# A state-space layer and a mixture of experts on one core: first shared products moved into the scan stage

## The chip, the cores and the metric

The kernel runs on one core of a Trainium2 chip. Its engines are TensorE (PE in the profile; PEld is its loading of weights), VectorE (DVE), ScalarE (ACT), GpSimd (POOL) and SyncE (SP, which here only issues transfers). SBUF is the memory that all of them read, PSUM the one that TensorE writes its products to, HBM the one outside. Engines run their own lists of instructions in order and wait for each other by semaphores. The metric is the device time of one execution in microseconds, median of several runs.

## The reference

The input x has 8 sequences of 1024 positions of 256 values, 8192 tokens in all, in float32. Two blocks are added to it one after the other.

```python
x = x + ssm(layernorm(x))
x = x + ffn(layernorm(x))

# ssm: for each sequence, channel d and state n
dt = soft_clamp(softplus(x @ W_dt.T + b_dt), 0.001, 0.1, 0.5)
dA = exp(soft_clamp(dt * A, -8, 8, 0.5))
h  = h * dA + (dt * x) * B            # 1024 steps, one after another
h  = where(t % 10 == 0, h * min(20 / norm(h), 1), h)
y  = sum_n(h * C) + D_param * x

# ffn: 15 experts, three of them per token, and a shared network of width 512
logits = xt @ gate_w.T;  weights = softmax of the three largest, normalised
y  = sum over the three: weight * (gelu(g) * xh * mult) @ fc2.T + bias, with xh, g = xt @ fc1.T + b
ys = (gelu(gs) * xs * s_mult) @ s_fc2.T + s_fc2_b, with xs, gs = xt @ s_fc1.T + s_fc1_b
```

`layernorm` takes mean and variance over the 256 values of a token.

## The kernel before

Tokens go in 16 groups of 512 (four tiles of 128), two groups to a sequence. There are four stages with a barrier between them.

The first stage loads a group, normalises it, stores x + D_param * norm to `x_skip` in HBM, and writes for all 16 groups the transposed norm and the raw step size dt to two arenas in SBUF, 256 channels (two halves, k) by 8192 tokens each.

The scan stage takes 64 units, one for each sequence b and state n, 8 units to a sequence (a batch). For a unit ScalarE makes the decay factors of the two channel halves, a tanh to SBUF (`tanh_z`) and an exp from there to PSUM (`decay(k)`, four banks). GpSimd fills one of three state buffers with two products of 128x1024 (L591). VectorE runs a scan over each half (L670), which multiplies by the decay and adds in place:

```python
h = state[j % STATES][:, k, :]
dve.tensor_tensor_scan(h, decay(k), h, 0.0, ALU.mult, ALU.add).then_inc(scanned, 1)
```

TensorE turns the scanned state back in five steps through two banks; VectorE multiplies three of them (five tiles of 256) by C and adds them to `y_acc` (L680), ScalarE scales the other two (three tiles) into `scaled`, and TensorE adds these up over the eight units of a batch in PSUM by products with the identity (`sum_y`, L625 and L630), from where VectorE takes them once per batch (`take_sum`). Squares of every tenth state are added by GpSimd (L579) and checked against a bound; if it is exceeded, another path, which did not run here, does the scan with the norm.

The third stage works on the 16 groups in four slots each, 64 slots, one for 128 of the 512 columns of the shared network. For a group: load, layer norm (VectorE's statistics, GpSimd's roots, ScalarE's normalisation), transposes, logits, the choice of three experts, ranks of the choices and their placing in tables, all in fixed slots after `turn_slot(g)`; and in each slot `fc1(q)`, the gate half and the x half of the first shared product, four matmuls of 512 columns that TensorE runs in two passes each, ScalarE's gelu and VectorE's `glu`. `fc2` makes the second product in two parts per group, `add_out` adds it to x. Beside that the experts' weights are loaded and scaled.

The fourth stage runs 208 tiles of the experts and adds their outputs. The change leaves it as it is.

The order on each engine is that of the written loops: one loop over units or slots per engine, and each instruction waits for the counts named in its `wait_ge`.

Of the kernel before, what the change touches and what calls it, by code (L numbers as in the profile page):

```python
# [32 lines left out]
def model_kernel(nc, x, W_dt_t, b_dt, W_bc_t, A_log, D_param, gate_t, fc1_t, fc1_b, mult_t, fc2_t,  # L33
# [26 lines left out]

    bc_rows = nc.dram_tensor("bc_rows", (2 * N, TOK), F32, kind="Internal").ap()
    choice_out = nc.dram_tensor("choice_out", (TOK * SLOTS + XT * P, D), F32, kind="Internal").ap()

    with ExitStack() as ctx:
# [73 lines left out]
        GN = GT * P  # L138
        with ExitStack() as part:
# [9 lines left out]
            weights_part = ExitStack()  # L149

            def sb(name, shape, dt=F32):
                return weights_part.enter_context(nc.sbuf_tensor(name, shape, dt))

            wdt = sb("wdt", [P, KD, D])
            wbc = sb("wbc", [P, KD, 2 * N])
            dbc = sb("dbc", [P, D])
            bdt = sb("bdt", [P, KD])
            one_col = sb("one_col", [P, 1])
            load_part = ExitStack()

            def sb(name, shape, dt=F32):
                return load_part.enter_context(nc.sbuf_tensor(name, shape, dt))

            CH = GT * P
            xin = [sb(f"xin{c}", [P, GT, D]) for c in range(4)]
            xn = [sb(f"xn{s}", [P, GT, D]) for s in range(2)]
            dx = [sb(f"dx{s}", [P, GT, D]) for s in range(2)]
            stats = [sb(f"stats{s}", [P, GT, 6]) for s in range(2)]
            meanvar = [sb(f"meanvar{s}", [P, GT, 2]) for s in range(2)]
            rstd = [sb(f"rstd{s}", [P, GT]) for s in range(2)]  # L170
            minus_mean = [sb(f"minus_mean{s}", [P, GT]) for s in range(2)]
            off = [sb(f"off{s}", [P, GT]) for s in range(2)]
            mag = [sb(f"mag{s}", [P, KD, CH]) for s in range(2)]
            bc = [sb(f"bc{c}", [2 * N, CH]) for c in range(4)]
            bc_kept, bc_sent = sem("bc_kept"), sems("bc_sent", 4)
            mean_turned, off_made = sem("mean_turned"), sem("off_made")

            c_loaded = sem("c_loaded")
            c_made = sem("c_made")
            c_a = sem("c_a")  # L180
            x_loaded, skip_stored = sems("x_loaded", 4), sems("skip_stored", 4)
            projected, mag_made, e_made, l_made, pos_made, sp_made, c_turned, c_kept = [sem(n) for n in (
                "projected", "mag_made", "e_made", "l_made", "pos_made", "sp_made", "c_turned", "c_kept")]
            (stats_made, aggregated, eps_added, rstd_made, xn_made, xn_turned, xT_written, dx_made,
             skip_made) = [sem(n) for n in (
                 "stats_made", "aggregated", "eps_added", "rstd_made", "xn_made", "xn_turned", "xT_written", "dx_made",
                 "skip_made")]

            with nc.Block() as block:
                @block.sync  # L190
                def _(sp):
                    sp.dma_start(wdt[:], W_dt_t.rearrange("(k p) e -> p k e", p=P)).then_inc(c_loaded, 16)
                    sp.dma_start(wbc[:], W_bc_t.rearrange("(k p) n -> p k n", p=P)).then_inc(c_loaded, 16)
                    sp.dma_start(dbc[:], D_param.partition_broadcast(P)).then_inc(c_loaded, 16)
                    with nc.allow_non_contiguous_dma(reason="small constants, once"):
                        sp.dma_start(bdt[:], b_dt.rearrange("(k p) -> p k", p=P)).then_inc(c_loaded, 16)
                    sp.dma_start(a_neg[:], A_log.rearrange("(k p) n -> p k n", p=P)).then_inc(c_loaded, 16)

                    def load(g, c):
                        sp.dma_start(xin[c][:], group_rows(x_rows, g)).then_inc(x_loaded[c], 16)  # L200

                    for c in range(4):
                        load(c, c)

                    def store_bc(j, c):
                        sp.wait_ge(bc_kept, j + 1)
                        sp.dma_start(bc_rows[:, ds(j * CH, CH)], bc[c][:]).then_inc(bc_sent[c], 16)

                    def step(it, c, g):
                        if not isinstance(g, int) or g > 3:  # L210
                            store_bc(g - 4, c)
                        sp.wait_ge(skip_made, g + 1)
                        sp.dma_start(group_rows(x_skip, g), xin[c][:]).then_inc(skip_stored[c], 16)
                        sp.wait_ge(skip_stored[c], (g - c) * 4 + 16)
                        if not isinstance(g, int) or g + 4 < GROUPS:
                            load(g + 4, c)
                    for g in range(GROUPS):
                        step(g // 4, g % 4, g)
                    for j in range(GROUPS - 4, GROUPS):
                        store_bc(j, j % 4)  # L220
# [4 lines left out]
                def _(pool):  # L225
# [41 lines left out]
                    def step(it, c, g):  # L267
                        if g + 1 < GROUPS:
                            rstds(g + 1, (g + 1) % 2)
# [1656 lines left out]
```

## Time and profile before

| | us |
|---|---|
| median of 3 runs (1759.91 to 1762.81) | 1761.89 |
| the profiled execution | 1759.98 |
| its span, first to last instruction | 1758.4 |

| stage | from, us | to, us |
|---|---|---|
| first | 0 | 147.9 |
| scan | 147.9 | 604.1 |
| routing and shared network | 604.1 | 1098.0 |
| experts | 1098.0 | 1758.4 |

In a table by stage a row names the stretch and its length, then the busy time of PE, PEld, DVE, ACT and POOL with the number of instructions in brackets, then the granted TensorE clock (1.00 is 2.4 GHz, 0.50 is 1.2), the busy share of the 16 DMA engines and GB/s. In a table by line a row has the line, the engine and the operation, what is written and read (buffer numbers left out; `bank` is PSUM, `arena_x`, `arena_dt`, `state`, `xin` and so on lie in SBUF), the shape, and the count; then busy us in total and mean ns of one, then idle time before them and what ended it. A timeline row has start and duration in us.

### The profile page before, as it was taken

How to read it: one execution, taken by the hardware profiler on the slowest of the kernel's cores; microseconds unless marked ns; L12 is line 12 of the kernel's file. 1: busy time of each engine (PE TensorE's matmuls, PEld its weight loads, DVE VectorE, ACT ScalarE, POOL GpSimd, SP SyncE). 2: the span in 40 equal slices, each digit the busy share in tenths (PEclk: the TensorE clock that was granted, in tenths of full speed). 3: DMA queues.
4: the chain of work that ended last, by engine and by line, in shares of the span. 5: the costliest groups of instructions: out<-in, count | busy, mean ns of one | idle time of the engine just before them, and what ended most of it. 6: DMA issues, size and time to landing. Idle time of an engine off the chain costs nothing. (4 is left out here: it accounts for less than half of the span.)

```text
span 1758.4 us, 25217 instructions
## 1 busy us (share of the span) xinstructions
PE 1504.8 (86%) x6120; PEld 953.5 (54%) x6120; DVE 1150.1 (65%) x2349; ACT 855.0 (49%) x1467; POOL 991.3 (56%) x835
## 2 busy tenths in 40 slices
PE   6893677776766569999999998899999999999995
PEld 3342444544544346666666666466666666666663
DVE  5664999999999654646465556345666666666665
ACT  6887989899898521221121211333434333333332
POOL 6896887888788332212121110566666666666662
PEclk9996888889799879999999999899999999999998
DMA  3333233233333154442121131323444545445454
GB/s 141 137 113 134 85 120 122 107 98 129 121 120 108 60 170 151 151 139 73 66 78 60 49 127 64 123 88 135 160 165 154 172 148 176 149 154 170 153 170 145
DMA packets 74193, 219.11 MB, mean 125 GB/s; under 512 B 14544, under 2 KB 15568, under 8 KB 73936
## 3 DMA queue, kind: packets, MB, share of 16 engines
q1 hardware_dynamic: 49840, 145.29, 24.5%
q0 software_dynamic: 19968, 54.55, 9.0%
q10 hardware_dynamic: 4256, 17.71, 3.0%
q8 instruction: 60, 0.98, 0.2%
q14 instruction: 69, 0.57, 0.1%
HBM read 147.78 MB, written 69.73 MB: 124 GB/s over the span
## 5 line engine op out<-in xcount | busy, mean ns | idle before, releaser
L1753 PE MATMUL bank<-arena_dt,xgT 128*128 x832 | 393.7, 596 | 0.1
L591 POOL TENSOR_TENSOR state<-arena_x,b_all 128x1024 f32<-128x1024 f32 x128 | 301.6, 2367 | 66.9 <-issue 64.4
L615 PE MATMUL bank<-ident,state 128*128 128x128 f32 x1024 | 202.3, 332 | 148.4 <-ACT scaled L528 71.2
L1718 POOL DMA_INDIRECT choice_out<-ye,ids x208 | 205.7, 989 | 163.7 <-DVE ye L1853 160.4
L670 DVE TENSOR_TENSOR_SCAN state<-bank,state 128x1024 f32<-128x1024 f32 x128 | 291.5, 2278 | 5.0 <-POOL state L591 4.9
L1225 POOL TENSOR_TENSOR b<-b,choice_no 128x768 f32<-128x768 f32 x32 | 68.1, 2127 | 349.8 <-DVE b L1487 349.8
L615 PEld LDWEIGHTS bank<-ident,state 128*128 128x128 f32 x1024 | 157.2, 211 | 199.4 <-DVE state L670 112.4
L1839 DVE TENSOR_TENSOR hid<-bank,arena_x 128x512 f32<-128x512 f32 x208 | 143.8, 691 | 183.3 <-PE bank L1753 183.3
L1709 POOL DMA_INDIRECT xg<-x_norm,tokens x208 | 202.3, 973 | 70.6 <-issue 60.9
L1819 ACT ACTIVATE gluT<-bank 128x256 f32<-128x256 f32 x208 | 79.7, 383 | 321.8 <-PE bank L1762 314.1
L1770 PE MATMUL bank<-arena_x,gluT 128*128 x832 | 213.9, 380 | 0.0
L1753 PEld LDWEIGHTS bank<-arena_dt,xgT 128*128 128x128 f32 x832 | 142.7, 191 | 100.7 <-issue 100.6
L1362 ACT ACTIVATE sgel<-bank,sb 128x512 f32<-128x512 f32 x64 | 44.0, 687 | 285.3 <-PE bank L1281 279.8
L519 ACT ACTIVATE bank<-tanh_z 128x1024 f32<-128x1024 f32 x128 | 131.7, 1029 | 39.3 <-DVE state L670 37.6
L680 DVE SCALAR_TENSOR_TENSOR y_acc<-bank,c_tok,y_acc 128x256 f32<-128x256 f32 x320 | 134.4, 469 | 23.7 <-PE bank L615 23.4
L1770 PEld LDWEIGHTS bank<-arena_x,gluT 128*128 128x128 f32 x832 | 141.9, 190 | 10.7
L1853 DVE TENSOR_TENSOR ye<-bank,b 128x256 f32<-128x256 f32 x208 | 88.3, 424 | 84.0 <-PE bank L1770 83.3
L513 ACT ACTIVATE tanh_z<-arena_dt,a_neg 128x1024 f32<-128x1024 f32 x128 | 139.4, 1138 | 0.1
L1281 PE MATMUL bank<-xnT,sw 128*128 128x512 f32 x256 | 124.4, 609 | 6.3 <-issue 6.3
L1286 PE MATMUL bank<-xnT,sw 128*128 128x512 f32 x256 | 120.8, 594 | 0.7 <-DVE sglu L1505 0.7
L1762 PEld LDWEIGHTS bank<-ident,glu 128*128 128x128 f32 x416 | 58.4, 141 | 110.6 <-issue 106.1
L1505 DVE SCALAR_TENSOR_TENSOR sglu<-bank,sb,sgel 128x512 f32<-128x512 f32 x64 | 47.7, 745 | 104.6 <-PE bank L1286 104.6
(197 smaller groups left out, 2356.4 us busy)
## 6 DMA issues: line engine op xcount, KB each, us to landing
b_all<-bc_rows SPq DMA_DIRECT2D x64, 512.0 KB, 3.7
y_in<-choice_out SPq DMA_DIRECT2D x32, 768.0 KB, 5.0
xin<-in_x SPq DMA_DIRECT2D x16, 512.0 KB, 3.5
x_skip<-xin SPq DMA_DIRECT2D x16, 512.0 KB, 2.6
y_acc<-x_skip SPq DMA_DIRECT2D x8, 1024.0 KB, 6.7
x_mid<-y_acc SPq DMA_DIRECT2D x8, 1024.0 KB, 6.5
arena_x<-x_mid SPq DMA_DIRECT2D x16, 512.0 KB, 4.4
xm<-x_mid SPq DMA_DIRECT2D x16, 512.0 KB, 3.3
```

What stands on the lines that cost most here:

```text
L513: last = act.activation(tanh_z[:, k, :], dtT4[:, k, b, :], ACT.Tanh, scale=a_neg[:, k, n:n + 1])
L519: act.activation(decay(k), tanh_z[:, k, :], ACT.Exp, scale=DA_HALF / SHARP).then_inc(decay_made, 1)
L591: pool.tensor_tensor(state[j % STATES][:, :, here], gT[:, :, b, here], b_all[j % BUFS][:, here].unsqueeze(1).to_broadcast([P, KD, TH]), AL ...
L615: last = pe.transpose(bank[:, TURN + (BY_PE * j + q) % 2, i * D + k * P:i * D + (k + 1) * P], state[j % STATES][:, k, t // GT * CH + t % G ...
L670: dve.tensor_tensor_scan(h, decay(k), h, 0.0, ALU.mult, ALU.add).then_inc(scanned, 1)
L680: last = dve.scalar_tensor_tensor(y_acc[b % 2][:, t, :], bank[:, TURN + (BY_PE * j + q) % 2, i * D:(i + 1) * D], c_tok[:, b * TB + t, n:n ...
L1281: last = pe.matmul(bank[:, 2 * (q % 2), :], sw1[:, k, FS + i * P:FS + (i + 1) * P], xT_j[:, k, :], start=(k == 0), stop=(k == KD - 1))
L1709: pool.indirect_dma_start(out=xg[c][:], out_offset=None, in_=x_norm, in_offset=bass.IndirectOffsetOnAxis(ap=tokens[:, j:j + 1], axis=0))\
L1718: pool.indirect_dma_start(out=choice_out, out_offset=bass.IndirectOffsetOnAxis(ap=ids[:, j:j + 1], axis=0), in_=ye[c][:], in_offset=None). ...
L1753: last = pe.matmul(bank[:, 2 + s, :], xgT[s][:, k, :], w1[:, k, ds(e_no * (2 * F), 2 * F)], start=(k == 0), stop=(k == KD - 1))
L1770: last = pe.matmul(bank[:, 6 + s, 0:D], gluT[s][:, k, :], w2[:, k, ds(e_no * D, D)], start=(k == 0), stop=(k == F // P - 1))
L1839: dve.tensor_tensor(hid[s][:], bank[:, 2 + s, :], b1[:, ds(e_no * (2 * F), 2 * F)], ALU.add).then_inc(hid_made, 1)
```

## The change

The first stage takes the groups in the order 8 to 15, 0 to 7 and keeps only half of the arenas. The first eight groups' transposed norm and step size are stored in HBM (`park`) and loaded back batch by batch (`load_batch`) when the scan stage has used up one of the first four batches. In the half that comes free the scan stage has new buffers.

In the scan stage the decay factors are made in place in SBUF: tanh and exp both write `z`, two buffers in `arena_x`, and the scan reads `z`. The four banks so freed, and the two of the sums, hold the early work. `sum_y` and `take_sum` go; GpSimd adds the three scaled tiles of a unit to `y_acc` in one addition of 768 columns (`add_scaled`), three units behind its products. From unit 10 on, groups 0 to 12 get their second layer norm, transposes and logits, and from unit 12 on one slot per unit of the first shared product: the gate half after TensorE's second turning step, the x half after its fourth; ScalarE evicts the gate half, VectorE the x half with its bias, and SyncE stores both to `hid_rows`, 512 KB per slot.

In the third stage the loop goes over groups, with three steps of run-out. Per step four slots are loaded from `hid_rows` into a ring of four, ScalarE makes the gelu in place, VectorE multiplies slots 0 and 2, GpSimd 1 and 3; GpSimd also adds the bias `sb2` and scales the experts' second weights, which VectorE did. Groups 13 to 15 (`LATE`) are still normalised, turned and multiplied here, one slot per step from step 2 on, by way of HBM as well. The other path of the scan gets its own first stage again.

```diff
+    KEEP, EARLY = 4, 13
...
+                        def park(j):
+                            sp.wait_ge(xT_written, j + 1)
+                            sp.wait_ge(sp_made, j + 1)
...
+                            sp.dma_start(x_parked[:, :, at], xs[:, :, at]).then_inc(parked[j % 2], 16)
+                            sp.dma_start(dt_parked[:, :, at], dts[:, :, at]).then_inc(parked[j % 2], 16)
...
-            def decay(k):
-                return bank[:, 2 * k:2 * k + 2, :].rearrange("p b t -> p (b t)")
+            z = [in_arena(arena_x, free_x, KD * T).rearrange("p (k t) -> p k t", k=KD) for _ in range(2)]
...
                     def exps(j, k):
-                        act.activation(decay(k), tanh_z[:, k, :], ACT.Exp, scale=DA_HALF / SHARP).then_inc(decay_made, 1)
+                        act.activation(z[j % 2][:, k, :], z[j % 2][:, k, :], ACT.Exp, scale=DA_HALF / SHARP)\
+                           .then_inc(decay_made, 1)
...
+                    def add_scaled(j):
...
+                        pool.wait_ge(y_scaled, BY_ACT * (j + 1))
+                        wait(pool, y_pooled, j)
+                        onto = y_acc[b % ACCS][:].rearrange("p t d -> p (t d)")[:, 4 * D:7 * D]
+                        pool.tensor_tensor(onto, onto, scaled[j % 2][:], ALU.add).then_inc(y_pooled, 1)
...
                         turn(j, 0)
                         turn(j, 1)
-                        if j > 0:
-                            sum_y(j - 1)
+                        for q in slot_at(j):
+                            fc1(q, 0, gate_done, gate_kept)
                         turn(j, 2)
                         turn(j, 3)
+                        for q in slot_at(j):
+                            fc1(q, 1, x_done, x_kept)
                         turn(j, 4)
...
                         h = state[j % STATES][:, k, :]
-                        dve.tensor_tensor_scan(h, decay(k), h, 0.0, ALU.mult, ALU.add).then_inc(scanned, 1)
+                        dve.tensor_tensor_scan(h, z[j % 2][:, k, :], h, 0.0, ALU.mult, ALU.add).then_inc(scanned, 1)
...
+                    def keep_x(q):
...
+                        dve.tensor_scalar(hid[q % HIDS][:, 1, :], bank[:, XS, :], sbx[:, i:i + 1], None, ALU.add)\
+                           .then_inc(x_kept, 1)
...
+                    def load_hid(q):
+                        ring_free(sp, q)
...
+                        sp.dma_start(hid[q % HIDS], hid_rows[q]).then_inc(hid_loaded[q % HIDS], 16)
...
+                    for s in range(SLOTS_ALL):
+                        for n in late_at(s, 1):
+                            turn(n)
+                        for e in fc1_at(s):
+                            fc1(e)
...
+                            place(s - 3, 0)
+                            place(s - 3, 1)
+                        if 0 <= s - 1 < GROUPS:
+                            fc2(s - 1, 0)
+                        if s < GROUPS:
+                            rank(s)
+                        if 0 <= s - 1 < GROUPS:
+                            fc2(s - 1, 1)
```

The order of VectorE in the scan stage, at a batch's end: L670 is the scan (named here by its form), L680 the addition to `y_acc`, L659 the check, L689 `take_sum`.

```order
L670 SCALAR_TENSOR_TENSOR state<-bank,state 128x1024
L680 SCALAR_TENSOR_TENSOR y_acc<-bank,c_tok,y_acc 128x256 x4
L670 SCALAR_TENSOR_TENSOR state<-bank,state 128x1024
L680 SCALAR_TENSOR_TENSOR y_acc<-bank,c_tok,y_acc 128x256
L659 SCALAR_TENSOR_TENSOR in_bounds<-bank,in_bounds 128x103
L689 TENSOR_TENSOR y_acc<-y_acc,bank 128x512
L689 TENSOR_TENSOR y_acc<-y_acc,bank 128x256
```

And now, in a batch that has early work: L830 is the scan, L840 the addition, L861 `keep_x`, L850 and L854 the statistics of a group, L867 the copy of its logits (every third buffer of `y_acc`, and `hid`, lie in `arena_dt`).

```order
L830 SCALAR_TENSOR_TENSOR state<-arena_x,state 128x1024
L840 SCALAR_TENSOR_TENSOR arena_dt<-bank,c_tok,arena_dt 128x256
L861 TENSOR_SCALAR arena_dt<-bank,sbx 128x512
L850 BN_STATS stats<-y_acc 128x6 x4
L854 BN_AGGR meanvar_1<-stats 128x2 x4
L830 SCALAR_TENSOR_TENSOR state<-arena_x,state 128x1024
L840 SCALAR_TENSOR_TENSOR arena_dt<-bank,c_tok,arena_dt 128x256 x4
L830 SCALAR_TENSOR_TENSOR state<-arena_x,state 128x1024
L840 SCALAR_TENSOR_TENSOR arena_dt<-bank,c_tok,arena_dt 128x256
L861 TENSOR_SCALAR arena_dt<-bank,sbx 128x512
L867 COPY arena_dt<-bank 128x4x15
```

The scan reads `arena_x`, where `z` lies, instead of `bank`; an eviction stands behind the second scan of each unit, and a group's statistics and logits follow it once in four units.

GpSimd in the scan stage before: L591 fills a state, L579 adds squares, L572 multiplies the next batch's input by its step size.

```order
L591 TENSOR_TENSOR state<-arena_x,b_all 128x2x512 x2
L579 TENSOR_TENSOR state_sq<-state_sq,sq_one 128x206
L572 TENSOR_TENSOR arena_x<-arena_x,arena_dt 128x1024
L591 TENSOR_TENSOR state<-arena_x,b_all 128x2x512 x2
L579 TENSOR_TENSOR state_sq<-state_sq,sq_one 128x206
```

And now, with L722, L688 and L681 for these three, L710 for `add_scaled`, L694 to L701 for a group's roots.

```order
L722 TENSOR_TENSOR state<-arena_x,b_all 128x2x512 x2
L710 TENSOR_TENSOR y_acc<-y_acc,scaled 128x768
L688 TENSOR_TENSOR state_sq<-state_sq,sq_one 128x206
L694 TENSOR_SCALAR rstd_1<-meanvar_1 128x4
L696 TENSOR_SCALAR minus_mean<-meanvar_1 128x4
L697 TENSOR_TENSOR rstd_1<-rstd_1,minus_half 128x4
L701 TENSOR_TENSOR off_1<-minus_mean,rstd_1 128x4
L722 TENSOR_TENSOR state<-arena_x,b_all 128x2x512 x2
```

The addition of the scaled tiles stands between a unit's products and its squares, and roots stand behind them once in four units.

TensorE in the third stage, one group before: L1281 and L1286 are the two halves of the first shared product, L1295 the second, L1248 the logits, L1271 the placing, L1239 the transposes, L1256 to L1261 the ranks.

```order
L1295 MATMUL bank<-sw,sglu 128x256 x8
L1248 MATMUL bank<-gate,xnT 128x15 x8
L1281 MATMUL bank<-xnT,sw 128x512 x2
L1286 MATMUL bank<-xnT,sw 128x512 x2
L1281 MATMUL bank<-xnT,sw 128x512 x2
L1286 MATMUL bank<-xnT,sw 128x512 x2
L1271 MATMUL bank<-b 120x128 x6
L1281 MATMUL bank<-xnT,sw 128x512 x2
L1286 MATMUL bank<-xnT,sw 128x512 x2
L1295 MATMUL bank<-sw,sglu 128x256 x8
L1271 MATMUL bank<-b 120x128 x6
L1239 MATMUL bank<-ident,arena_x 128x128 x8
```

And one step now: L1702 places, L1731 is the second product, L1687 to L1692 rank, L1721 is the first product of a late slot.

```order
L1702 MATMUL bank<-b 120x128 x12
L1731 MATMUL bank<-sw,sglu 128x256 x8
L1687 MATMUL bank<-ones,seen 15x1
L1690 MATMUL bank<-arena_x 128x60
L1692 MATMUL bank<-seen,ones 128x60
L1731 MATMUL bank<-sw,sglu 128x256 x8
```

Four slots of the first product stood between the parts of the second; now the placing of one group, the second product of another and the ranks of a third follow each other.

## Rows read from the trace of the kernel before

**Rows 1.** Busy time by stage: length, then each engine's.
```profile
0.00:147.90 147.90, 114.65 (x384) 52.23 (x384) 82.73 (x192) 112.44 (x166) 114.49 (x110) 0.98 0.34 120
147.90:604.10 456.20, 309.36 (x1312) 214.10 (x1312) 420.68 (x476) 400.00 (x529) 367.29 (x199) 0.86 0.32 109
604.10:1098.00 493.90, 448.62 (x1928) 298.31 (x1928) 267.15 (x863) 95.68 (x148) 101.28 (x109) 0.96 0.30 105
1098.00:1758.40 660.40, 632.17 (x2496) 388.87 (x2496) 379.51 (x819) 246.88 (x625) 408.29 (x417) 0.98 0.45 151
```

**Rows 2.** Costliest groups of VectorE in the scan stage.
```profile
L670 DVE TENSOR_TENSOR_SCAN state<-bank,state 128x1024 f32<-128x1024 f32 x128 | 291.5, 2278 | 5.0 <-POOL state L591 4.9
L680 DVE SCALAR_TENSOR_TENSOR y_acc<-bank,c_tok,y_acc 128x256 f32<-128x256 f32 x320 | 134.4, 469 | 23.7 <-PE bank L615 23.4
```

**Rows 3.** Groups of GpSimd in the scan stage.
```profile
L591 POOL TENSOR_TENSOR state<-arena_x,b_all 128x1024 f32<-128x1024 f32 x128 | 301.6, 2367 | 66.9 <-issue 64.4 <-DVE arena_x L664 1.2 <-POOL arena_x L572 1.2
L572 POOL TENSOR_TENSOR arena_x<-arena_x,arena_dt 128x1024 f32<-128x1024 f32 x15 | 35.5, 2366 | 6.5 <-ACT arena_dt L504 6.4
L579 POOL TENSOR_TENSOR state_sq<-state_sq,sq_one 128x206 f32<-128x206 f32 x56 | 35.0, 624 | 9.9 <-ACT sq_one L543 9.9
```

**Rows 4.** One line each: duration ns, min/median/max, first and last start.
```profile
L670 DVE TENSOR_TENSOR_SCAN state<-bank,state x128: 2265/2277/2291, 161.6 to 593.9; 128x1024 f32<-128x1024 f32 x128
L591 POOL TENSOR_TENSOR state<-arena_x,b_all x128: 2340/2368/2387, 156.8 to 583.4; 128x1024 f32<-128x1024 f32 x128
```

**Rows 5.** Timeline of GpSimd and VectorE in the first stage: start, duration.
```profile
119.38 2.37 POOL L256 TENSOR_TENSOR xin<-xin,dx 128x1024 f32<-128x1024 f32 x1
120.12 2.71 DVE L300 TENSOR_TENSOR dx<-xn,dbc 128x1024 f32<-128x1024 f32 x1
121.71 3.34 POOL L263 TENSOR_TENSOR arena_dt<-arena_dt,mag 128x1024 f32<-128x1024 f32 x1
```

**Rows 6.** The same in the third stage.
```profile
859.19 0.90 DVE L1491 TENSOR_TENSOR b<-b,column 128x720 f32<-128x720 f32 x1
859.36 4.00 POOL L1225 TENSOR_TENSOR b<-b,choice_no 128x768 f32<-128x768 f32 x1 [6.26 <-DVE b L1487]
860.01 2.02 DVE L1523 TENSOR_TENSOR arena_x<-arena_x,wmul 128x1792 f32<-128x1792 f32 x1
```

**Rows 7.** Timeline of GpSimd, first and last instruction of one group's roots.
```profile
863.44 0.23 POOL L1183 TENSOR_SCALAR rstdb<-meanvarb 128x4 f32<-128x4 f32 x1
865.12 0.20 POOL L1191 TENSOR_TENSOR offb<-minus_meanb,rstdb 128x4 f32<-128x4 f32 x1
```

**Rows 8.** Timeline of TensorE in the third stage.
```profile
719.94 0.20 PE L1256 MATMUL bank<-ones,seen 128*15 128x1 f32 x2
720.56 1.94 PE L1281 MATMUL bank<-xnT,sw 128*128 128x512 f32 x4
724.05 3.62 PE L1295 MATMUL bank<-sw,sglu 128*128 128x256 f32 x16
745.16 1.54 PE L1271 MATMUL bank<-b 128*120 128x128 f32 x12
```

**Rows 9.** Timeline of VectorE in the third stage.
```profile
735.52 0.41 DVE L1428 MAX8 best<-arena_dt 128x8 f32<-128x16 f32 x4
738.36 0.80 DVE L1457 TENSOR_TENSOR seen<-seen,arena_x 128x15 f32<-128x15 f32 x4
745.37 0.69 DVE L1517 TENSOR_TENSOR xm<-xm,bank 128x512 f32<-128x512 f32 x1 [1.02 <-PE bank L1295]
1084.18 0.24 DVE L1545 COPY arena_x<-bank 120x80 f32<-120x80 f32 x1
```

**Rows 10.** Timeline of SyncE's issues at the third stage's start.
```profile
609.92 2.85 SPq L1137 DMA_DIRECT2D arena_x<-x_mid  x4
619.01 2.90 SPq L1159 DMA_DIRECT2D sb<-in_s_fc_b  x1
```

**Rows 11.** The page: bytes moved in 40 slices of the span.
```profile
GB/s 141 137 113 134 85 120 122 107 98 129 121 120 108 60 170 151 151 139 73 66 78 60 49 127 64 123 88 135 160 165 154 172 148 176 149 154 170 153 170 145
```

More of the change, by code:

```diff
@@ L164, in model_kernel @@
[L164 to L172, printed above, removed]
@@ L543, in square, with keep_gate, normalise, copy_xnT @@
                         act.activation(onto[:], state[j % STATES][:, :, 0:T:SEG], ACT.Square).then_inc(sq_taken, 1)
+                    def keep_gate(q):
+                        act.wait_ge(gate_done, q + 1)
+                        wait(act, hid_stored[q % HIDS], 16 * (q // HIDS))
+                        act.activation(hid[q % HIDS][:, 0, :], bank[:, GATE, :], ACT.Copy).then_inc(gate_kept, 1)
+                    def normalise(g):
+                        act.wait_ge(off_made, g + 1)
+                        wait(act, xn2_turned, g - 1)
+                        wait(act, xn2_stored[g % 2], 16 * (g // 2))
+                        for i in range(GT):
+                            last = act.activation(xn2[g % 2][:, i, :], y_acc[g // 2 % ACCS][:, g % 2 * GT + i, :], ACT.Identity,
+                                                  bias=off[g % 2][:, i:i + 1], scale=rstd[g % 2][:, i:i + 1])
+                        last.then_inc(xn2_made, 1)
+                    def copy_xnT(g):
+                        act.wait_ge(xn2_turned, g + 1)
+                        wait(act, x_done, KS * (g - 1))
+                        wait(act, logits_done, g - 1)
+                        act.activation(xnT[g % 2], bank[:, XN_TURN:XN_TURN + KD, :], ACT.Copy).then_inc(xnT_made, 1)
                     clamp_dt(0)
@@ L988, in model_kernel @@
+                early_part.close()
+                end_phase()
         with ExitStack() as part:
@@ new lines, in _ @@
+                    pool.tensor_tensor(sw2[:], sw2[:], smul[:].unsqueeze(2).to_broadcast([P, KS, D]), ALU.mult)\
+                        .then_inc(s_scaled, 1)
+                    rstds(0)
+                    for s in range(SLOTS_ALL):
+                        if s < GROUPS:
+                            glu(KS * s + 1)
+                            glu(KS * s + 3)
+                            add_bias(s)
+                        if 0 <= s - 2 < GROUPS:
+                            numbers(s - 2)
+                        for n in late_at(s, 0):
+                            if n > 0:
+                                rstds(n)
+                        if 0 <= s - 9 < 4:
+                            pool.wait_ge(w2_loaded, 16 * (1 + W2N))
+                            scale_w2(s - 9)
@@ new lines, in fc1 @@
+                    def fc1(e):
+                        n, i = e // KS, e % KS
+                        pe.wait_ge(xnT_made, n + 1)
+                        for h, bank_no, done, kept in ((FS, 0, gate_done, gate_kept), (0, 1, x_done, x_kept)):
+                            wait(pe, kept, e)
+                            for k in range(KD):
+                                last = pe.matmul(bank[:, bank_no, :], sw1[:, k, h + i * P:h + (i + 1) * P],
+                                                 xnT[:, k, :], start=(k == 0), stop=(k == KD - 1))
+                            last.then_inc(done, 1)
@@ new lines, in _ @@
+                    act.dma_start(wmul[:], mult_t.rearrange("(k p) e -> p k e", p=P)).then_inc(w2_loaded, 16)
+                    for s in range(GROUPS):
+                        gelu(KS * s)
+                        gelu(KS * s + 1)
+                        gelu(KS * s + 2)
+                        for e in fc1_at(s):
+                            keep_fc1(e)
+                        for n in late_at(s, 1):
+                            copy_xnT(n)
+                        gelu(KS * s + 3)
+                        for n in late_at(s, 0):
+                            normalise(n)
+                        if 1 <= s <= W2N:
+                            at = ds((s - 1) * W2P, W2P)
```

1376 lines of the change are left out of this document (838 added, 538 removed).

## The prediction

> **What bounds the kernel now.** I read the busy times by stage first [rows 1]. The profiled execution took 1760.0 us, 1.6 more than its span, in four stages: the first to 147.9, the scan stage 456.2 long, routing and the shared network 493.9, the experts 660.4. The change leaves the experts alone (TensorE busy 632.2 of 660.4). In the scan stage VectorE is busy 420.7 us, ScalarE 400.0, GpSimd 367.3, TensorE 309.4: VectorE bounds it, ScalarE is close. In the third stage TensorE is busy 448.6 of 493.9 and VectorE 267.2: TensorE bounds it.
>
> Next the groups of the scan stage [rows 2, 3]: 291.5 us of VectorE are 128 scans, and 301.6 us of GpSimd are the 128 products that fill the scans' states. Then the spread of these two [rows 4]: scans took 2.27 to 2.29 us and products 2.34 to 2.39, all 128 of each alike, though they run at the same time. Neither feels the other. The scan reads one operand from PSUM (bank) and one from SBUF (state).
>
> Where VectorE reads two operands from SBUF while GpSimd works, it looks otherwise. dx<-xn,dbc [rows 5] starts at 120.12 under a GpSimd addition that ends at 121.75, and takes 2.71 us, to 122.83; the GpSimd addition recorded from 121.71 takes 3.34 where the one before it took 2.37: it begins in earnest when dx is over. Undisturbed, dx would be the 1.1 us that lie between 121.75 and 122.83. At 859.36 a GpSimd product [rows 6] takes 4.00 us: a comparison (L1491) and a scaling (L1523) of VectorE, both with two SBUF operands, end at 860.09 and 862.03, and 1.33 us later the product is done. So in these rows the two engines take turns, instruction by instruction, and a waiting VectorE gets its turn between two GpSimd instructions.
>
> **The scan stage after.** The edit that decides is small: the decay factors go from PSUM (bank) to SBUF (z), so that a scan reads z and state, two SBUF operands. No row shows such a scan beside GpSimd. If it takes turns as the rows of L300 and L1523 do, the stage lasts as long as the scans and GpSimd's instructions together; VectorE's additions and evictions, with one SBUF operand, still lie beside GpSimd's. The Trainium skill says so outright (SBUF — State Buffer, Who interferes with whom): a VectorE instruction with two SBUF inputs contends with a GpSimd instruction that reads SBUF, by an exclusive lock held for the whole instruction. The trace agrees for L300 and L1523.
>
> The sum:
> - scans, 291.5 [rows 2];
> - GpSimd as before, 301.6 + 35.5 + 35.0 = 372.1 [rows 3];
> - new on GpSimd, 64 additions of scaled blocks of 768 columns. The rows give 624 ns for 206 columns and 2367 for 1024 [rows 3], a line of 2.13 ns per column, so 1.82 us each, 116.6. Bounds: 1.33 us, what 768 columns took after the wait in [rows 6], 85; and 2.37, the whole 1024, 151;
> - new on GpSimd, roots for 13 groups, 863.44 to 865.32, 1.9 each [rows 7], 24;
> - together 804. Before the first product and behind the last scan I leave 9 + 8 us as now;
> - time in which neither has its turn: between 0 and 60; I take 20, less than the 35.5 by which the stage of before exceeds its busiest engine [rows 1]. Two new waits can make it. ScalarE's normalise of a group waits for GpSimd's roots, which stand one unit further on in GpSimd's order, and behind it on ScalarE wait the next unit's tanh and exp. And TensorE's first transposes wait for the gate, the first product's weights and its biases, three loads that SyncE issues behind six others; behind them wait the first additions of VectorE, while GpSimd still has three states to fill.
>
> That is 841 against 456.2: **+385**, some 12.9 us for each of the 64 units. The rest of the edits hide in it. ScalarE's evictions, normalisations and copies, VectorE's 52 evictions of 512 columns (about 0.69 each, as L1517 [rows 9]), the measures and TensorE's 52 early slots (3.49 each by [rows 8], TensorE now busy 4.8 per unit) all fit: ScalarE has 400.0 / 64 = 6.3 us a unit now, VectorE 6.6, and none of the two gets more than 2 a unit on average. Without that cover, that is without the turns, they are what the first rival prices. TensorE's summing of the scaled blocks and VectorE's take of the sums go, off the path. SyncE gains one store of 512 KB per slot and two loads of 1 MB per parked batch; at 12.9 us a unit the stage moves fewer bytes per us than the expert stage does now.
>
> **The first stage.** Groups are taken as 8 to 15, then 0 to 7, and SyncE parks the first eight in HBM, two stores each, behind the store of bc and before a wait for a later event of GpSimd (add_log of four groups back precedes add_skip). The issues fall in time in which SyncE waits. 16 issues at 0.71, the mean of the four loads at 609.92 [rows 10], would be 11 if all were late. I take 2, bounds 0 and 11.
>
> **The third stage after.** For groups 0 to 12 no first product is made; gate and x halves come back from HBM, four slots of 512 KB per step. A step of the new loop runs from the counts that VectorE reads for group s-1 to the same for group s:
> - TensorE places group s-3, 2 x 1.54; second product 3.62; ranks, 719.94 to 720.56, 0.62; second product 3.62 [rows 8]: 10.9;
> - VectorE adds the second half, 0.69, keeps a placing, about 0.3, finds the best three, chooses and multiplies a glu, 735.52 to 739.16, 3.64 (a glu stands in that stretch too), and begins the rows, about 0.5 [rows 9]: 5.1.
>
> 16.0 in a ring, and half a microsecond for turns with GpSimd (two glu, a bias and two products a step): **16.5**, for 13 steps 214. The late groups' first products, 3.49 a step, lie in VectorE's 5.1. Before the steps: SyncE now issues four loads of hid, constants and weights ahead of x2, so 609.92 to 621.9 as in [rows 10], then a load and a measure, to about 628: 24. The first three steps have half the work: 27 with VectorE alone, and the last three 28. The tables from 1084.18 to the stage's end stay, 13.8 [rows 9, 1]. Sum 307 against 493.9: **-187**.
>
> The bytes bound it from the other side. A step moves 2.1 MB of hid, 1.05 of x_mid, 1.0 of expert weights and 0.5 of late slots, 4.6 MB. The highest slice of the page is 176 GB/s [rows 11], at which a step takes 26 us; by the busy share, 0.45 at 151 GB/s in the expert stage [rows 1], sixteen full engines would move 336, 13.8 us. I take the ring's 16.5, nearer to the share, since a slice shows what was asked and not what could be moved. Bounds of the step: 14 and 21, so 182 to 273 for 13, and the stage 275 to 366.
>
> **Sum.** 1760.0 + 385 - 187 + 2 = 1960; the median of the runs lies 1.9 over the profiled execution, so **1962**. Its own range: scan stage +333 (the additions at 85, nothing idle) to +459 (at 151, 60 idle), third stage -219 to -128, first 0 to 11: 1876 to 2104.
>
> **Rivals.**
> 1. A scan with two SBUF operands does not take turns, or hardly. For it: rows 4 show a scan and GpSimd untouched by each other, and a scan needs 2.2 ns per column, twice what dx needs, so it may leave room. Against: every long VectorE instruction with two SBUF operands that met GpSimd's shows the wait. Then GpSimd bounds the stage with 372 + 117 + 24 = 513, ScalarE and VectorE not far under it; with 30 idle and the 17 at the ends 560, +104: 1762 + 104 - 187 + 2 = **1681**, faster. The sign turns where scans and GpSimd overlap by more than about 200 us of the scans' 291.5.
> 2. Scan and GpSimd share half: a scan in turn holds GpSimd up for half of its time. 146 us less than the forecast: **1816**, still slower.
> 3. GpSimd keeps its turn until it waits for something. In [rows 5] it does not. Then VectorE stands through four GpSimd instructions and their overlap with TensorE's turns is lost; I price it at one more addition and half a product, 3 us a unit, 64 units, +192: **2154**.
> 4. The third stage is bound by its transfers at the 26 us above: 13 x 9.5 = 124 more, **2086**. For it, no slice so far moved more than 176; against, the busy share.
>
> **How the numbers follow.** Forecast 0.72, rival 1 0.13, rival 2 0.05, rival 3 0.04, rival 4 0.06. The range from 1810 to 2110 leaves out rival 1, rival 3 and the edges of the forecast, some 0.2. A measurement here can tell 0.2% from no change, 3.5 us. Only rival 1 is faster: 0.13; within 0.2% falls next to nothing, 0.01; slower 0.86.
>
> **What would show it.** Right: scans of about 4 to 4.6 us on average where they were 2.28, or GpSimd products stretched beyond 2.4 by the same sum; scans and GpSimd together as long as the stage, near 840; the third stage near 310 with steps of 16 to 17 and TensorE waiting for VectorE's seen. Wrong: scans that stay at 2.28 and products at 2.37 while both run (rival 1); a stage over 1000 us (rival 3); ScalarE's gelu waiting for loads of hid, and steps of over 20 us (rival 4); a first stage longer than 159.

## The result: 1915 us, slower by 8.7%, and the profile after

The changed kernel takes 1915.32 us (median of 4, 1911.73 to 1915.78) against 1761.95; the ratio is 1.0868, interval 1.0849 to 1.0887. The forecast was 1962, with its own range from 1876 to 2104. The profiled execution has a span of 1913.9 us. By stage, with the columns of [rows 1] (length, then TensorE, weight loads, VectorE, ScalarE, GpSimd, granted clock, DMA share, GB/s):

```profile
0.00:150.40 150.40, 113.89 (x384) 52.00 (x384) 83.73 (x192) 112.63 (x165) 113.06 (x110) 0.98 0.48 174
150.40:910.60 760.20, 468.21 (x1784) 297.86 (x1784) 590.47 (x629) 460.68 (x646) 744.52 (x316) 0.75 0.36 122
910.60:1253.90 343.30, 246.67 (x1200) 199.03 (x1200) 251.61 (x692) 71.06 (x107) 167.88 (x110) 0.87 0.66 229
1253.90:1913.90 660.00, 632.17 (x2496) 388.89 (x2496) 379.80 (x819) 247.45 (x625) 408.49 (x417) 0.98 0.45 151
```

Against [rows 1]: first stage +2.5, scan stage +304.0, third -150.6, experts -0.4, together +155.5. GpSimd is busy 744.5 of the scan stage's 760.2 us, where it was busy 367.3 of 456.2.

The durations of one line each (min/median/max in ns), which answer to [rows 4]:

```profile
L830 DVE TENSOR_TENSOR_SCAN state<-arena_x,state x128: 2272/3401/4383, 164.2 to 898.7; 128x1024 f32<-128x1024 f32 x128
L722 POOL TENSOR_TENSOR state<-arena_x,b_all x128: 2328/2362/4376, 159.4 to 889.0; 128x1024 f32<-128x1024 f32 x128
L688 POOL TENSOR_TENSOR state_sq<-state_sq,sq_one x56: 609/2600/2627, 191.6 to 903.7; 128x206 f32<-128x206 f32 x56
```

Before, all 128 products lay within 47 ns of each other. Now a GpSimd instruction has two lengths that differ by 2.0 us, whatever its size: 2.36 or 4.37 for a product, 0.61 or 2.61 for a square. Their timeline (start, duration) tells why. First GpSimd's, then VectorE's, of the same 8 us:

```profile
187.83 3.81 POOL L710 TENSOR_TENSOR y_acc<-y_acc,scaled 128x768 f32<-128x768 f32 x1
191.59 2.61 POOL L688 TENSOR_TENSOR state_sq<-state_sq,sq_one 128x206 f32<-128x206 f32 x1
194.16 2.35 POOL L722 TENSOR_TENSOR state<-arena_x,b_all 128x1024 f32<-128x1024 f32 x1
```

```profile
187.19 2.83 DVE L830 TENSOR_TENSOR_SCAN state<-arena_x,state 128x1024 f32<-128x1024 f32 x1
189.94 0.45 DVE L840 SCALAR_TENSOR_TENSOR y_acc<-bank,c_tok,y_acc 128x256 f32<-128x256 f32 x1
190.32 3.47 DVE L830 TENSOR_TENSOR_SCAN state<-arena_x,state 128x1024 f32<-128x1024 f32 x1
193.71 1.63 DVE L840 SCALAR_TENSOR_TENSOR y_acc<-bank,c_tok,y_acc 128x256 f32<-128x256 f32 x4
```

The addition L710 begins at 187.83 under a scan that ends at 190.02, and takes 3.81 instead of 1.80: it does its work from about 189.8 to 191.6. The next scan begins at 190.32, finds the addition at work, and ends at 193.79, 2.15 us after it; the square L688 is recorded from 191.59 and takes 2.61 instead of 0.61. Both engines record their wait as busy time. VectorE's addition between the two scans (L840, one operand in PSUM) takes its usual 0.45 beside GpSimd's. In the records of the stage 115 GpSimd instructions are longer by 1.8 to 2.1 us than the shortest of their line, and 13 more, the short last step of a group's roots, by 1.35 (one by 1.07) against the 0.20 of the same step in [rows 7]: 247.5 us in all, and 128 instructions for 128 scans. So GpSimd's own work is 744.5 - 247.5 = 497.

### The profile page after: what moved, and what is told of

It reads as the page before. It is cut to its first block and busy times, and to the rows that moved or that the text cites. A ratio compares the mean times of both kernels' runs of the same rounds, so it can differ in the third digit from the quotient of the medians.

```text
span 1913.9 us, 25136 instructions
## 1 busy us (share of the span) xinstructions
PE 1460.9 (76%) x5864; PEld 937.8 (49%) x5864; DVE 1305.6 (68%) x2331; ACT 891.8 (47%) x1543; POOL 1433.9 (75%) x953
## 5 line engine op out<-in xcount | busy, mean ns | idle before, releaser
L830 DVE TENSOR_TENSOR_SCAN state<-arena_x,state 128x1024 f32<-128x1024 f32 x128 | 407.8, 3187 | 40.3 <-POOL state L722 40.1
L722 POOL TENSOR_TENSOR state<-arena_x,b_all 128x1024 f32<-128x1024 f32 x128 | 416.8, 3276 | 2.4 <-DVE arena_x L824 1.2
L770 PE MATMUL bank<-arena_x,arena_dt 128*128 128x512 f32 x416 | 239.6, 706 | 0.0
L840 DVE SCALAR_TENSOR_TENSOR y_acc<-bank,c_tok,y_acc 128x256 f32<-128x256 f32 x240 | 100.7, 466 | 88.7 <-PE bank L753 88.7
L2190 PEld LDWEIGHTS bank<-arena_x,gluT 128*128 128x128 f32 x832 | 141.9, 190 | 10.7
L606 ACT ACTIVATE scaled<-bank,c_tok 128x256 f32<-128x256 f32 x192 | 76.6, 469 | 139.6 <-PE bank L753 139.6
L591 ACT ACTIVATE arena_x<-arena_dt,a_neg 128x1024 f32<-128x1024 f32 x128 | 139.4, 1139 | 0.0
L596 ACT ACTIVATE arena_x<-arena_x 128x1024 f32<-128x1024 f32 x128 | 134.5, 1052 | 0.0
L770 PEld LDWEIGHTS bank<-arena_x,arena_dt 128*128 128x128 f32 x416 | 87.7, 234 | 66.8 <-issue 66.8
L1731 PE MATMUL bank<-sw,sglu 128*128 128x256 f32 x512 | 117.8, 384 | 0.0
L2227 ACT ACTIVATE act_g<-hid 128x256 f32<-128x256 f32 x208 | 86.6, 416 | 54.4 <-DVE hid L2259 54.4
```

What stands on the lines that cost most here:

```text
L591: act.activation(z[j % 2][:, k, :], dtT4[:, k, b % KEEP, :], ACT.Tanh, scale=a_neg[:, k, n:n + 1]).then_inc(tanh_made, 1)
L596: act.activation(z[j % 2][:, k, :], z[j % 2][:, k, :], ACT.Exp, scale=DA_HALF / SHARP)\
L722: pool.tensor_tensor(state[j % STATES][:, :, here], gT4[:, :, b % KEEP, here], b_all[j % BUFS][:, here].unsqueeze(1).to_broadcast([P, KD, ...
L770: last = pe.matmul(bank[:, (GATE, XS)[h], :], sw1[:, k, (FS, 0)[h] + i * P:(FS, 0)[h] + (i + 1) * P], xnT[g % 2][:, k, :], start=(k == 0), ...
L830: dve.tensor_tensor_scan(h, z[j % 2][:, k, :], h, 0.0, ALU.mult, ALU.add).then_inc(scanned, 1)
L1731: last = pe.matmul(bank[:, (6, 2)[p], i * D:(i + 1) * D], sglu[j % 2][:, k, (2 * p + i) * P:(2 * p + i + 1) * P], sw2[:, k, :], start=(k = ...
```

## The experiments

All times are medians; "scan" and "third" are the lengths of these stages in the profiled execution, taken at the same borders. One execution can lie some way from the median: that of e3 took 1772.0 us, 12 more, that of e9 1714.7, 13 more, that of e11 1735.0, 5 less; the others lie within 4.

| run | us | ratio to before (95%) | scan | third |
|---|---|---|---|---|
| before | 1759 to 1762 | 1 | 456 | 494 |
| the change | 1915.3 | 1.0868 (1.0849 to 1.0887) | 760 | 343 |
| e1 | 1937.9 | 1.1016 (1.0998 to 1.1034) | 637 | 496 |
| e2 | 1795.2 | 1.0208 (1.0191 to 1.0225) | 642 | 343 |
| e3 | 1760.4 | 1.0018 (0.9991 to 1.0045) | 618 | 345 |
| e4 | 1829.7 | 1.0412 (1.0393 to 1.0430) | 676 | 342 |
| e5 | 1762.4 | 1.0017 (1.0000 to 1.0033) | 605 | 344 |
| e6 | 1905.6 | 1.0834 (1.0813 to 1.0855) | 760 | 335 |
| e7 | 1884.2 | 1.0705 (1.0686 to 1.0723) | 760 | 314 |
| e8 | 1749.5 | 0.9940 (0.9927 to 0.9953) | 595 | 347 |
| e9 | 1701.5 | 0.9666 (0.9652 to 0.9680) | 563 | 342 |
| e10 | 1756.5 | 0.9989 (0.9968 to 1.0011) | 595 | 352 |
| e11 | 1740.1 | 0.9886 (0.9867 to 0.9904) | 592 | 334 |

**e1, the decay factors' move alone, on the kernel before** (to make room, `b_all` has two buffers instead of three).

```diff
-act.activation(decay(k), tanh_z[:, k, :], ACT.Exp, ...)
+act.activation(z[j % 2][:, k, :], z[j % 2][:, k, :], ACT.Exp, ...)
-dve.tensor_tensor_scan(h, decay(k), h, 0.0, ...)
+dve.tensor_tensor_scan(h, z[j % 2][:, k, :], h, 0.0, ...)
```

> The kernel before, with one edit of the change alone: the decay factors stand in SBUF (z, two buffers) and the scan reads them there; to make room b_all has two buffers where it had three. Turns theory (a scan with two SBUF operands and a GpSimd instruction exclude each other; in the changed kernel's trace 115 GpSimd instructions of the scan stage are longer by 2.0 us each): GpSimd's 367 us of work plus 128 scans at 2.0 is 623, with some 15 at the ends a stage of about 640 against 456, so 1762 + 185 = 1947 (1920 to 1985), and GpSimd hardly idle in the stage. Rival (the stage grew because of the added work: the additions, roots, evictions and early slots, and the place of the decay factors matters little): 1762, within 20 us.

Measured 1937.9, the scan stage 636.7. The stage by engine, and GpSimd's products:

```profile
145.80:782.50 636.70, 390.87 (x1312) 255.68 (x1312) 495.82 (x476) 400.14 (x529) 615.70 (x199) 0.66 0.23 78
...
L588 POOL TENSOR_TENSOR state<-arena_x,b_all x128: 2335/4350/4372, 154.8 to 761.4; 128x1024 f32<-128x1024 f32 x128
```

GpSimd is busy 615.7 us with the same 199 instructions that took 367.3 before [rows 1]: +248, about 2.0 for each scan. The rival is out: the place of the decay factors alone costs 180 us in this stage, with nothing else added.

**e2 and e3, the decay factors back to PSUM, half and all.** e2 puts those of channel half 0 into banks 2 and 3. e3 puts all into banks 2 to 5; it then transposes the normalised blocks in the two banks of the turned states, and makes logits and norms in the bank of the x halves.

```diff
-act.activation(z[j % 2][:, k, :], z[j % 2][:, k, :], ACT.Exp, ...)
+act.activation(decay(j, k), z[j % 2][:, k, :], ACT.Exp, ...)     # e2: bank for k = 0, z for k = 1
+act.activation(decay(k), z[j % 2][:, k, :], ACT.Exp, ...)        # e3: bank for both
```

> The changed kernel with the decay factors of half the scans (channel half 0) written to PSUM and read there; the other half stays in SBUF. Turns theory: 64 scans instead of 128 hold GpSimd up, 64 x 2.0 = 128 us less, the scan stage 760 - 128 = 632 as long as GpSimd bounds it, up to 650 if other engines come into it: 1915 - 119 = 1796 (1780 to 1815). The scans from PSUM last 2.28 us each, those from SBUF are the only ones longer. Rival (added work makes the stage long): 1915, within 20 us.

> The changed kernel with all decay factors in PSUM again, as the kernel before has them, and everything else of the change kept. To make room the normalised blocks are transposed through the two banks of the turned states, and the logits and norms share the bank of the x halves. Turns theory: no scan holds GpSimd up, its own 497 us and about 16 at the ends are the least, 513; ScalarE (461 of work) and VectorE come close to it, so 8.2 to 9.0 us for each of the 64 units, 525 to 576, and in all 1915 - 760 + 525 to 576 = 1680 to 1731, faster than both kernels. Rival (added work): about 1900, no less than 1850.

e2 took 1795.2, stage 641.7, as the turns theory has it. In this one kernel the two sorts of scan stand side by side (first two rows); in e3 neither scan nor product feels the other (last two):

```profile
L836 DVE TENSOR_TENSOR_SCAN state<-bank,state x64: 2255/2280/2292, 162.0 to 775.9; 128x1024 f32<-128x1024 f32 x64
L836 DVE TENSOR_TENSOR_SCAN state<-arena_x,state x64: 2278/2592/4431, 164.2 to 779.7; 128x1024 f32<-128x1024 f32 x64
```

```profile
L840 DVE TENSOR_TENSOR_SCAN state<-bank,state x128: 2255/2280/2292, 161.5 to 754.8; 128x1024 f32<-128x1024 f32 x128
L726 POOL TENSOR_TENSOR state<-arena_x,b_all x128: 2329/2358/2382, 156.7 to 742.6; 128x1024 f32<-128x1024 f32 x128
```

The added lengths of GpSimd's instructions, summed over the records, are 247 us with 128 scans in SBUF, 130 with 64, and 7 with none. But e3 took 1760.4, not the 1680 to 1731 expected. Its stage is 618 us, though GpSimd is busy for only 503 of it:

```profile
147.70:765.90 618.20, 464.64 (x1784) 290.29 (x1784) 478.24 (x629) 461.35 (x646) 502.78 (x316) 0.81 0.45 150
```

So the second half of the holds was worth 35 us by the medians, and not 128: without them something else bounds the stage near 600.

**e4, the additions of the scaled blocks cut to 4 columns.**

```diff
-pool.tensor_tensor(onto, onto, scaled[j % 2][:], ALU.add)
+pool.tensor_tensor(onto[:, 0:4], onto[:, 0:4], scaled[j % 2][:, 0:4], ALU.add)
```

> The changed kernel; GpSimd's additions of the scaled blocks cover 4 columns of 768, so most of that sum is left out. Turns theory, GpSimd being the bound: the stage loses the additions' own time, 64 x (1.80 - 0.2) = 102 us, and the 64 x 2 scans still hold GpSimd up for 2.0 us each: 1915 - 102 = 1813 (1800 to 1830). If the additions met scans that would otherwise have met nothing, up to 28 us more goes (14 of the 64 were held up): 1785. Rival (TensorE, busy 468 us of the stage at a granted clock of 0.75, or ScalarE sets the stage): under 30 us less, 1885 or more.

Measured 1829.7, 86 less, at the upper edge of the turns theory's range; the rival is out. GpSimd's busy time fell by 120 (744.5 to 624.6), more than the additions' 102, but the stage by 84 only: GpSimd now stands idle for 52 of 676. That it bounds the changed kernel's stage holds; that the next bound lies close below it shows here too.

**e5, e8 and e9: what bounds the stage without holds.** e5 and e8 move TensorE's work of a unit in e3 about, and let ScalarE instead of VectorE keep the logits.

```diff
 # TensorE, one unit j; "turn" transposes states
-# e3: turn 0, turn 1, logits or norms, gate half, turn 2, turn 3, x half, turn 4
+# e5: turn 0, turn 1, gate half, turn 2, turn 3, turn 4, logits or norms, x half
+# e8: turn 0, turn 1, gate half, turn 2, turn 3, x half, turn 4, logits or norms
```

> The changed kernel with all decay factors in PSUM as in the run before it of that kind, and another order around the first product: TensorE makes the logits, the norms and the x half behind the last turned states of a unit (before: logits and norms ahead of the first product, the x half ahead of the last turn), logits and norms lie in the gate's bank, ScalarE keeps the logits, and VectorE keeps an x half one unit later. In the run before it no instruction of GpSimd was held up, yet a unit took 9.2 us and one in four 12 to 16, VectorE waiting for TensorE's logits and turns. If that order is the cause: units of 7.9 to 8.8 us, the scan stage 510 to 565 instead of 618, in all 1650 to 1710. Rival (ScalarE's 461 us of work, or TensorE at a granted clock of 0.81, sets the stage): no less than 1740.

> As the run e5, all decay factors in PSUM, but TensorE makes the x half of the first product ahead of the last turn again, in the time in which it waits for ScalarE's scaling, and the logits and norms stay behind the last turn. Theory: without the holds the scan stage is bound by TensorE's chain of a unit (turns, first product, a wait for ScalarE's scaling, the last turn), which stood in series in e5 (605 us) and had the logits in it in e3 (618). With both out of the way about 8.2 to 8.8 us a unit, a stage of 540 to 580, in all 1690 to 1735. Rival (the stage stays at 600 to 620 whatever TensorE's order, as ScalarE, VectorE and GpSimd at 8 us of work a unit each miss one another): 1745 to 1765.

> As the run e8, with the first product summed over one half of the channels only, so the other half of that sum is left out: two matmuls fewer for each half of a slot, 52 x 4 x 0.47 us = 98 us of TensorE at full clock, more at the lower one. TensorE's chain theory: 40 to 100 us less than e8. Rival (ScalarE, VectorE and GpSimd set the stage): within 20 us of e8.

e5 missed: 605 us of stage where 510 to 565 were expected, and a median no better than e3's. e8's 1749.5 lies in the rival's range, its stage of 595 just under it. e9's median lies 48 us under e8's, which is the lower end of the chain theory's 40 to 100; the two profiled executions differ by 38, of which 32 lie in the scan stage. So neither theory has it alone. The stages by engine, e8 and e9:

```profile
147.80:743.00 595.20, 438.90 (x1784) 277.55 (x1784) 475.43 (x616) 459.94 (x659) 503.14 (x316) 0.82 0.46 156
```

```profile
147.90:711.20 563.30, 385.34 (x1576) 257.36 (x1576) 475.38 (x616) 458.00 (x659) 502.05 (x316) 0.73 0.48 165
```

A stretch of e3 shows the chain: VectorE's two waits in a unit with a group's logits (first its rows, then TensorE's).

```profile
543.12 0.22 DVE L877 COPY arena_dt<-bank 128x60 f32<-128x60 f32 x1 [2.35 <-PE bank L785]
543.25 2.28 DVE L840 TENSOR_TENSOR_SCAN state<-bank,state 128x1024 f32<-128x1024 f32 x1
550.21 0.48 DVE L850 SCALAR_TENSOR_TENSOR arena_dt<-bank,c_tok,arena_dt 128x256 f32<-128x256 f32 x1 [4.68 <-PE bank L759]
```

```profile
539.64 3.44 PE L785 MATMUL bank<-sgate,arena_x 128*128 128x15 f32 x16
542.92 3.76 PE L776 MATMUL bank<-arena_x,arena_dt 128*128 128x512 f32 x4
546.47 1.49 PE L759 MATMUL bank<-ident,state 128*128 128x128 f32 x6
```

The four matmuls of a half slot take 3.76 us here, where the granted clock is 0.58 (540 to 550 us), near the lower of its two levels, and 1.94 in [rows 8]; the turned states that VectorE adds stand behind them. In e9 TensorE's busy time in the stage fell by 54 us and not by 98, at a granted clock of 0.73 against 0.82. Repeats of one kernel differ along with the clock too: e3 took 1752.8 us at a mean clock of 0.906 and 1776.6 at 0.896, e9 1697.1 at 0.891 and 1714.7 at 0.873, while the change's four runs lie within 4 us at 0.867 to 0.868. Which of the two follows the other is not shown.

No engine is busy for more than 85% of e8's stage. Its first twelve units, ahead of the early slots, take 6.9 us each on average where the kernel before takes 6.6, and the later ones 9.5 where that takes 6.9. What is shown: the time goes into the units with early work, and TensorE's early product is part of the bound (e9). How the rest divides among TensorE's order, its clock, and three engines with 7.2 to 7.9 us of work in a unit of 9.3 stays open.

**e6, e7, e10 and e11: the third stage.** e6 loads half of each first product; e7 cuts GpSimd's bias and w2 scaling to 4 columns; e10 (on e8) gives the bias to TensorE and the scaling to ScalarE; e11 (on e8) gives the scaling alone to ScalarE, and lets TensorE start turns before the first product's weights are there.

```diff
-sp.dma_start(hid[q % HIDS], hid_rows[q])                                  # e6
+sp.dma_start(hid[q % HIDS][:, 0, :], hid_rows[q, :, 0, :])
-pool.tensor_tensor(xm[j % 2][:], xm[j % 2][:], sb2 ..., ALU.add)          # e7: 4 columns; e10: none
+pe.matmul(bank[...], ones[0:1, :], sb2[0:1, :], start=False, stop=True)   # e10
-pool.tensor_tensor(rows_k, rows_k, wmul ..., ALU.mult)                    # e7: 4 columns; e10, e11: none
+act.activation(w2_e, w2_e, ACT.Copy, scale=wmul[:, k, e:e + 1])           # e10, e11: 30 of them
-pe.wait_ge(s_loaded, 48)                                                  # e11: moved to the first slot
```

> The changed kernel; the third stage loads only the gate half of each first product, 256 KB instead of 512, and multiplies it by itself, so the x halves are left out. Loads theory (the third stage, 343 us where 307 was forecast, waits for its transfers: ScalarE stood 136 us for these loads): the 13 steps fall from 18.2 to 16.5 us or less and the start shortens, 25 to 40 us less in all, 1875 to 1890. Turns theory (VectorE's instructions with two SBUF operands last 70 us longer than undisturbed in this stage, beside GpSimd's biases, scalings and glu): the step stays, 1905 to 1920.

> The changed kernel; in the third stage GpSimd's additions of the bias (16 of 2.4 us) and its scalings of w2 (4 of 3.4) cover 4 columns each, so bias and scaling are left out for the rest. Turns theory: about half of VectorE's 70 us of lengthening goes and the step falls by 1 to 2 us, 15 to 35 us less, 1880 to 1900. Loads theory: 1905 to 1920.

> As the run e8, and in the third stage GpSimd neither adds the bias (TensorE adds it as one more matmul with a row of ones) nor scales w2 (ScalarE does, 30 copies with a scale): nothing is left out. Turns theory of the third stage: the 29 us that e7 gave by leaving these two out are given here too, less a few for the added matmuls: 15 to 32 us less than e8. Rival (TensorE's and ScalarE's added work takes their place): within 8 us of e8.

> As the run e8, with ScalarE scaling w2 (30 copies with a scale) instead of GpSimd, the bias left on GpSimd as in e8, and TensorE waiting for the first product's weights before the first slot only, no longer before its first transposes; nothing is left out. From e10: its third stage was bound by TensorE, 128 one-row matmuls of 0.35 us for the bias. Without these, turns theory: four of GpSimd's long instructions (3.4 us each) no longer hold VectorE up, 4 to 10 us less than e8, and 0 to 5 more at the start of the scan stage: 1735 to 1746. Rival (ScalarE's copies delay the gelu, and the start is hidden): within 3 us of e8.

e6: 1905.6, the stage 8 us shorter. e7: 1884.2, the stage 29 us shorter; the 13 steps average 16.15 us there, 17.78 in e6 and 18.15 in the change. So the stage waits for turns between VectorE and GpSimd first and for its loads little, although ScalarE stood 136 us for these. The changed kernel's rows of VectorE and GpSimd:

```profile
1144.11 2.34 DVE L1878 COPY all_best<-best 128x12 f32<-128x12 f32 x1
1146.36 0.16 DVE L1879 CAST best_f<-best_at 128x12 f32<-128x12 uint32 x1
1146.55 1.11 DVE L1884 SCALAR_TENSOR_TENSOR choice_no<-best_f,choice_all 128x12 f32<-128x12 f32 x1
```

```profile
1142.81 3.60 POOL L1618 TENSOR_TENSOR arena_x<-arena_x,wmul 128x2048 f32<-128x2048 f32 x1
1146.38 1.26 POOL L1604 TENSOR_TENSOR sglu<-hidr 128x512 f32<-128x512 f32 x1
```

```profile
ACT hidr L1796 <- DMA hidr<-hid_rows: 136.5, 39, 8.1
```

A copy of 12 columns waits 2.2 us for the end of GpSimd's scaling, and a product of 12 columns 0.9 us for GpSimd's glu. Not every short instruction does so; the searches for the largest, which read one SBUF operand too, all keep their length, though more than half of them begin beside a GpSimd instruction:

```profile
L1878 DVE COPY all_best<-best x16: 172/172/2337, 939.9 to 1199.8; 128x12 f32<-128x12 f32 x16
L1869 DVE MAX8 best<-arena_dt x64: 144/158/171, 938.8 to 1198.9; 128x8 f32<-128x16 f32 x64
```

e10 missed: 1756.5, 7 more than e8, within the rival's 8. Its third stage by engine, 100 us from the middle of it, and two groups of TensorE there (busy us, mean ns of one), the second product and the added matmuls:

```profile
742.50:1094.40 351.90, 285.59 (x1328) 205.40 (x1328) 222.34 (x692) 83.60 (x137) 120.47 (x90) 0.91 0.64 223
850.00:950.00 100.00, 95.41 (x452) 65.80 (x450) 70.60 (x205) 31.00 (x53) 41.05 (x27) 1.00 0.77 269
```

```profile
L1723 PE MATMUL bank<-sw,sglu 128*128 128x256 f32 x512 | 126.0, 389 | 0.0
L1726 PE MATMUL bank<-sb,ones 1*128 1x256 f32 x128 | 44.4, 426 | 0.0
```

VectorE and GpSimd are relieved (222 and 120 us where the change has 252 and 168), but the one-row matmuls take 44 us and TensorE becomes the bound: it is busy for 95 of the 100 us in the middle, and most steps are an even 18.4 us. e11, without them, took 1740.1, 9.4 less than e8 and within its 1735 to 1746. It leaves nothing out and is 1.1% faster than the kernel before: 0.9886 (0.9867 to 0.9904).

## Why the prediction was right, and which terms were off

**Right: what decides.** The decay factors' move to SBUF makes scans and GpSimd take turns, the scan stage grows by more than the third gives back, and rival 1 falls (e1, and the two sorts of scan in e2). Rival 2, sharing by halves, falls too: a hold is 2.0 of a scan's 2.28 us. Rival 3 falls: VectorE gets its turn after one GpSimd instruction, as in the timeline above. The sign that was named, scans of 4 to 4.6 us on average, came in part: they average 3.19, since 116 us of waiting stand in VectorE's records of them and 247 in GpSimd's. The Trainium skill's rule (SBUF — State Buffer, Who interferes with whom), a lock held for the whole instruction, agrees with the rows but for 0.27 us of each scan.

**The scan stage: 841 forecast, 760 measured.** The scans' term, 291.5, was mis-sized: they hold GpSimd for 247.5, 2.0 each for 115 and 1.35 for most of the other 13, -44. GpSimd's own work was put at 372.1 + 116.6 + 24 = 513 and is 497, -16. This is in part a matter of counting: the three groups of 372.1 are 367.3 of busy time in [rows 1], and in e3, without holds, the same 316 instructions are busy for 503. Ends and idle time, 37, came to 760.2 - 744.5 = 15.7, -21: of the two new waits named, neither made GpSimd stand, though ScalarE's normalising did wait 134 us in all for the roots.

**The third stage: 307 forecast, 343.3 measured.** To the third group's counts it took 70 us, not 51, +19. Of these, 4 lie ahead of the first measure (28, not 24). The rest lies in the first three steps: there the four products of the hot rows took 4.8 and 4.2 us in two of the four groups met there, where they take 0.8 undisturbed, and ScalarE's gelu stood 7 us for a load in each of three; the shares are not separated. The 13 steps took 236, 18.15 each, not 16.5, +22. The end took 37 where 28 + 13.8 were put, -5. The mis-sized term of the steps is the "half a microsecond for turns with GpSimd". If each of VectorE's instructions in this stage is set against the shortest of its line, 70 us are waits, 4.4 for each of 16 groups: glu, the hot rows, and also short copies and products. In e7, where GpSimd's bias and scaling are short, these waits come to 37 us and the step to 16.15, next to the ring of 16.0. So the long GpSimd instructions made the difference, though e7's 29 us also hold GpSimd's own shorter work. Rival 4, a step bound by transfers at 26 us, falls by the 18.15 measured and by e6, which halves the loads and takes 0.4 off a step. Its premise had been shaky: the page of the changed kernel has a slice of 304 GB/s, where [rows 11] showed 176 at most.

**The first stage** grew by 2.5, 2 were put.

**What the prediction hid.** It said that the rest of the edits hide behind GpSimd, and priced the stage without turns at 560. In e3, e5 and e8, without holds, it is 595 to 618. Those layouts also share banks that the change keeps apart, so they bound that case from above only; but none made the 1681 of rival 1. By e8 the early work of 13 groups costs the scan stage (595 - 456) / 13 = 10.7 us a group and gives (494 - 347) / 13 = 11.3 back in the third. So in these layouts the change is worth next to nothing even without the turns, from 0.2% slower (e3, e5) to 0.6% faster (e8). The forecast's two errors, -81 and +36, partly cancelled; that its sum came within 47 us owes something to luck.

## What to carry to other kernels

Before an operand is moved from PSUM to SBUF to free banks, count the SBUF operands of the VectorE instruction that reads it: with two, nearly its whole length (here 2.0 of 2.28 us) was added to GpSimd's. The sign of it in a trace is one line with two lengths a constant apart, since the wait is recorded as busy time. When one engine bounds a stage, look how far below it the next ones stand: here removing 247 us of waits gained 153 to 166 by the medians, since something else, TensorE's early product among it, held the stage near 600. Short copies, casts and products of VectorE on a critical chain can pay for a long GpSimd instruction that they meet, however few columns they have.

## What the runs showed of the hardware that was not expected

- A scan with two SBUF operands holds a GpSimd instruction up for 2.0 us of its 2.28, the same for an addition of 4 columns (0.19 and 2.18 us in e4) and for a product of 1024 (2.36 and 4.37).
- VectorE's copies with one SBUF operand wait for GpSimd as well: L1878, 12 columns, 0.17 us undisturbed and 2.34 beside a scaling. The searches L1869, with one SBUF operand as well, do not: 64 of them took 0.14 to 0.17 us.
- A matmul that sums over one row is no cheaper than one over 128: at 256 columns 426 ns on average against 389 in the same trace (e10), and 44.4 us of TensorE's busy time for 128 of them.
